# A Mamba block with experts: where the softplus logarithm lands, who drives the scan, who adds the skip term, and when z is projected

## The chip, the core and the metric

The program runs on one core of one Trainium2 chip. The metric is the device time of one execution, in microseconds (us). The kernel before took 4174.23, 4176.74 and 4176.61 us in three runs, median 4176.61 us.

Five engines work side by side and meet only at semaphores: TensorE (PE in the profile, its weight loads PEld), VectorE (DVE), ScalarE (ACT), GpSimd (POOL) and SyncE (SP), which here only issues DMAs. Each engine takes its instructions in the order in which they were written.

## The reference

x has 4 batches of 2048 tokens of 256 channels, fp32. A bidirectional Mamba layer with a residual and a layer norm comes first, then a top-2 mixture of 8 experts (and 2 null experts), again with a residual and a layer norm. What the change touches is the Mamba direction:

```python
xc = silu(causal_dwconv(xi, conv_w, conv_b))            # 512 channels, 4 taps
x_dbl = xc @ xproj_w.T                                  # dt (16), B (16), C (16)
delta = softplus(dt @ dtproj_w.T + dtproj_b)
A = -exp(A_log)
h = exp(delta[:, :, None] * A) * h + (delta * xt)[:, :, None] * B[:, None, :]   # 16 states
y = (h * C).sum(states) + D * xc
out = y * silu(z)                                       # xi, z: the halves of in_proj(x)
```

It runs forward and backward over the tokens, and both results are averaged and projected.

## The kernel before

The first part is the scan loop. It goes through 16 **units** (`NU`): one direction of one stretch of 1024 tokens. A unit has 64 **steps**, numbered j = 0 to 63 within it and s over all: 4 channel tiles of 128 channels (a **group** g, a quarter of the unit) times 16 states. Each step is one recurrence over 1024 tokens. For each step:

- ACT makes the decay, `exp(delta * A)`, three steps ahead (`make_decay`, L870), and saves the last state for the next stretch (`save_carry`, L884, in every other unit).
- The **drive**, `delta * x * B`, is made by one of three engines. By default PE spreads the row of B over 128 partitions into PSUM (`spread`, L578) and DVE multiplies it by `dx` there (`drive`, L1026). In the steps of `POOL_STEPS` GpSimd makes it in SBUF from a row loaded by DMA (L1120), and ACT writes that step's decay into PSUM (L891). In the steps of `ACT_STEPS` ACT scales eight transposed tiles of `dx` (`scale_dx`, L860) and PE turns them back into PSUM (`turn_drive`, L606); DVE then has only the scan.
- DVE scans (L1048, or L1038 where the operands change places).
- GpSimd multiplies the state by C (`weigh`, L1129), and PE adds the product up in `y_ps` by transposes (`reduce`, L616), three steps behind the spread.

The order is written out by hand: on each engine a function `unit(u, j, s)` is called for every step, and tables of step numbers say in which step each piece of side work stands. Side work for the next group is softplus: two activations from PSUM (`pre_taken`, L809 and L810), `exps` (L816), `poly` (L822, L824) and `ln` (L829) on ACT, `times_e` (L1099) on GpSimd, the minimum `soft` (L1017) on DVE, `add_soft` (L1104) and `make_dx` (L1112) on GpSimd. Side work for the next unit is the convolution by tap diagonals (`conv`, L533), SiLU, the small projections, and for a later chunk of 512 tokens the projections to xi and z (`into`, L517), copied out by ACT (L751, L761) and stored by SP.

Side products of PE go through two PSUM banks, `work[0]` and `work[1]`, in the fixed alternating order of the list `PLACE`; the next user of a bank waits until the one before has been taken. `START` places the softplus pieces at the same offsets in each group. States are kept in 4 buffers (`RING`), C rows in 6 (`CRING`), decays in 4 (`DECAYS`), drives in 2 (`u_ps`). So the scan of step s waits for GpSimd's product of step s-4, and the spread of step s waits for the scan of step s-2.

One wait is put in by hand. In the step in which DVE forms the softplus minimum from two SBUF tiles, GpSimd stands still until that is done:

```python
if j % NS == START[j // NS] + 7 and g + 1 < GROUPS:
    pool.wait_ge(soft_ready, g + 2)
```

The second part (`experts`), after the loop, gates by z, projects and runs the experts; the change leaves it alone.

Of the kernel before, what the change touches and what calls it, by code (L numbers as in the profile page):

```python
# [80 lines left out]
def bank_order():  # L81
# [5 lines left out]
    keys += [("xdbl", 0, 0), ("xdbl", 0, 1), ("turn_b", 0, 0), ("pre", 0, 0), ("pre", 0, 1)]  # L87
    keys += [("turn", 3, 0), ("turn", 3, 1)] + [("xi", 3, m) for m in range(CT)]
    for u in range(NU):
        v, q = later(u), front_of(u)  # L90
        keys += [("z", u + 3, 3)] if u > 0 and real(u + 3) else []
        for k in range(CT):
            keys += [("turn_dx", CT * u + k, h) for h in (0, 1)]
            keys += [("pre", CT * u + k + 1, h) for h in (0, 1)] if CT * u + k + 1 < GROUPS else []
            if k < 2 and v is not None:
                keys += [("conv", v, c) for c in (range(CONVS_FIRST) if k == 0 else range(CONVS_FIRST, 2 * CT))]
            if k == 2:
                keys += [("turn", q, 0), ("turn", q, 1)]
                keys += [("xdbl", v, 0), ("xdbl", v, 1), ("turn_b", v, 0)] if v is not None else []
        keys += [("xi", q, m) for m in range(CT)] if real(q) else []  # L100
        keys += [("z", q, m) for m in range(len(z_steps(q)))]
# [1559 lines left out]
```

## Time and profile before

| what | us |
|---|---|
| median of three runs | 4176.61 |
| the profiled execution, its own time | 4176.69 |
| its span, first to last instruction | 4174.9 |
| span up to the first scan | 110.13 |
| first scan's start to last scan's end | 3287.34 |
| what follows the last scan | 777.43 |

The profiled execution's own time is 1.8 us longer than its span. Busy time is the union of an engine's instructions in a stretch; neighbours overlap slightly at their ends, so a mean duration times a count can exceed the busy time. A busy PE isn't PE at its peak.

### The profile page before, as it was taken

To read this page: it belongs to the slowest core of one execution; us is meant where nothing else is said; L and a number is where in the kernel's file an instruction comes from. 1 tells how busy PE (TensorE), PEld (TensorE's weight loads), DVE (VectorE), ACT (ScalarE), POOL (GpSimd) and SP (SyncE) were. 2 spreads that over 40 slices of the span, in tenths; PEclk is the share of its full clock that TensorE was granted. 3 is DMA by queue.
4 is the path that set the end of the run, shared out by engine and by line. 5 is a ranking of instruction groups with operands and counts; after the bars stand their busy time and mean duration, and the time that the engine had idled before them with its cause. 6 is when DMAs were issued, how large, how long until landed. Compare 5 with 4: busy or idle time off the path is not lost. (4 is left out here: it accounts for less than half of the span.)

```text
span 4174.9 us, 53023 instructions
## 1 busy us (share of the span) xinstructions
PE 3512.3 (84%) x17024; PEld 2255.9 (54%) x17248; DVE 3720.8 (89%) x3203; ACT 2794.6 (67%) x4986; POOL 3196.2 (77%) x1485
## 2 busy tenths in 40 slices
PE   7888888888888888888888888878787769999998
PEld 3555555555555555555555555555555545555554
DVE  0999999999999999999999999999999966666666
ACT  4787888878887888788878887878787741111110
POOL 1899999999999999999999999999999950000000
PEclk9999999999999999999999999999998889999999
DMA  4566667676667676766676767665666661211110
GB/s 141 189 231 213 225 222 249 224 236 205 238 207 235 221 251 217 239 212 238 213 232 223 250 210 239 213 221 202 233 207 218 202 212 56 91 61 61 70 57 16
DMA packets 346257, 801.61 MB, mean 192 GB/s; under 512 B 32216, under 2 KB 159712, under 8 KB 340736
## 3 DMA queue, kind: packets, MB, share of 16 engines
q1 hardware_dynamic: 345984, 798.34, 56.5%
q8 instruction: 127, 2.08, 0.2%
q14 instruction: 146, 1.20, 0.1%
HBM read 718.54 MB, written 79.69 MB: 191 GB/s over the span
## 5 line engine op out<-in xcount | busy, mean ns | idle before, releaser
L1129 POOL TENSOR_TENSOR c_sb<-state,c_sb 128x1024 f32<-128x1024 f32 x1024 | 2399.6, 2368 | 152.5 <-DVE series L1017 78.9
L616 PEld LDWEIGHTS y_ps<-ident,c_sb 128*128 128x128 f32 x8192 | 1003.1, 148 | 485.5 <-issue 333.6
L870 ACT ACTIVATE decay<-delta,neg_a 128x1024 f32<-128x1024 f32 x896 | 1021.8, 1141 | 282.3 <-DVE state L1048 278.7
L616 PE MATMUL y_ps<-ident,c_sb 128*128 128x128 f32 x8192 | 1136.7, 286 | 60.1 <-POOL c_sb L1129 58.8
L1048 DVE TENSOR_TENSOR_SCAN state<-decay,carry,u_ps 128x1024 f32<-128x1024 f32 x448 | 1042.9, 2342 | 13.3 <-PE u_ps L606 1.3
L1048 DVE TENSOR_TENSOR_SCAN state<-decay,u_ps 128x1024 f32<-128x1024 f32 x448 | 1017.3, 2282 | 18.4 <-PE u_ps L606 6.5
L1026 DVE TENSOR_TENSOR u_ps<-dx,u_ps 128x1024 f32<-128x1024 f32 x672 | 811.8, 1208 | 29.2 <-PE u_ps L578 29.0
L578 PE MATMUL u_ps<-parts,row_sel 128*128 128x512 bf16 x1121 | 397.5, 423 | 236.9 <-DVE state L1048 190.2
L1321 POOL TENSOR_SCALAR rs<-mv 128x4 f32<-128x4 f32 x32 | 7.3, 229 | 719.9 <-DVE mv L1494 719.9
L860 ACT ACTIVATE dxs<-dxT,bT 128x128 f32<-128x128 f32 x1792 | 546.0, 391 | 0.0
L1392 PE MATMUL pE<-w_exp,x1T 128*128 128x512 f32 x1024 | 473.5, 612 | 40.3 <-DVE v L1578 40.3
L533 PE MATMUL work<-win,tap_diag 128*128 128x512 f32 x1024 | 504.1, 605 | 0.0
L1578 DVE SCALAR_TENSOR_TENSOR v<-pE,cw,v 128x256 f32<-128x256 f32 x512 | 247.1, 483 | 166.6 <-PE pE L1392 148.2
L606 PE MATMUL u_ps<-ident,dxs 128*128 128x128 f32 x1792 | 243.6, 280 | 163.7 <-ACT dxs L860 135.1
L1392 PEld LDWEIGHTS pE<-w_exp,x1T 128*128 128x128 f32 x1024 | 193.0, 195 | 265.7 <-issue 191.7
L606 PEld LDWEIGHTS u_ps<-ident,dxs 128*128 128x128 f32 x1792 | 199.2, 143 | 214.1 <-issue 154.9
L1120 POOL TENSOR_TENSOR decay<-decay,dx 128x1024 f32<-128x1024 f32 x128 | 303.3, 2370 | 0.1
L578 PEld LDWEIGHTS u_ps<-parts,row_sel 128*128 128x128 bf16 x1344 | 113.8, 104 | 340.8 <-DVE state L1048 228.7
L884 ACT ACTIVATE carry<-state 128x1 f32<-128x1 f32 x512 | 100.8, 197 | 260.9 <-DVE state L1048 259.5
L517 PE MATMUL work<-xnT,w_in 128*128 128x512 f32 x512 | 253.0, 622 | 17.4 <-ACT io L751 9.9
L533 PEld LDWEIGHTS work<-win,tap_diag 128*128 128x128 f32 x1024 | 193.1, 197 | 134.2 <-issue 107.3
L1451 ACT ACTIVATE cwT<-pT 8x512 f32<-8x512 f32 x16 | 9.4, 587 | 365.3 <-PE pT L1414 365.3
(134 smaller groups left out, 3985.6 us busy)
## 6 DMA issues: line engine op xcount, KB each, us to landing
c_sb<-bc_rows SPq DMA_DIRECT2D x1024, 512.0 KB, 5.9
decay<-bc_rows SPq DMA_DIRECT2D x128, 512.0 KB, 3.9
win<-xi_all SPq DMA_DIRECT2D x24, 1030.0 KB, 7.8
xi_all<-io SPq DMA_DIRECT2D x64, 256.0 KB, 3.5
y_half<-ys SPq DMA_DIRECT2D x64, 256.0 KB, 7.6
z_all<-io SPq DMA_DIRECT2D x64, 256.0 KB, 4.8
y_fwd<-y_half SPq DMA_DIRECT2D x64, 256.0 KB, 6.4
y_all<-ys SPq DMA_DIRECT2D x64, 256.0 KB, 7.5
```

The lines of the kernel that those rows point to most:

```text
L517: last = nc.tensor.matmul(bank(key)[:, :], w_in[:, k, at:at + P], xnT[:, k, :], start=(k == 0), stop=(k == KC - 1))
L533: last = nc.tensor.matmul(bank(key)[:, :], tap_diag[:, m, k, :], win[:, h, m, at:at + T], start=(k == 0), stop=(k == TAPS - 1))
L578: last = nc.tensor.matmul(u_ps[s % 2][:, half(h)], row_sel[:, n:n + 1].to_broadcast([P, P]), parts[:, u % 2, half(h)], start=True, stop=True)
L606: last = nc.tensor.transpose(u_ps[s % 2][:, tile(t)], dxs[:, k % 2, tile(t)], ident[:, :])
L616: last = nc.tensor.matmul(y_ps[:, k * P:(k + 1) * P], c_sb[:, r % CRING, k * P:(k + 1) * P], ident[:, :], is_transpose=True, start=(n == 0 ...
L860: last = nc.scalar.activation(dxs[:, k % 2, tile(t)], dxT[:, tile(t)], ACT.Copy, scale=bT[:, u % 2, t, n:n + 1])
L870: nc.scalar.activation(decay[:, s % DECAYS, :], delta[:, g % 2, :], ACT.Exp, scale=neg_a[:, unit_of(u)[2], m, n:n + 1]).then_inc(decay_rea ...
L1026: nc.vector.tensor_tensor(out=u_ps[s % 2][:, :], in0=dx[:, g % 2, :], in1=u_ps[s % 2][:, :], op=ALU.mult).then_inc(drive_done, 1)
L1048: nc.vector.tensor_tensor_scan(state[:, s % RING, way], decay[:, s % DECAYS, way], u_ps[s % 2][:, way], first, ALU.mult, ALU.add).then_inc ...
L1120: nc.gpsimd.tensor_tensor(out=decay[:, s % DECAYS, :], in0=decay[:, s % DECAYS, :], in1=dx[:, g % 2, :], op=ALU.mult).then_inc(pool_drive_ ...
L1129: nc.gpsimd.tensor_tensor(out=c_sb[:, s % CRING, :], in0=state[:, s % RING, :], in1=c_sb[:, s % CRING, :], op=ALU.mult).then_inc(hc_ready, 1)
L1392: last = nc.tensor.matmul(pE[m % BANKS][:, :], x1T[:, slot, k, t * P:(t + 1) * P], w_exp[:, k, e * 2 * DM:(e + 1) * 2 * DM], start=(k == 0 ...
```

## The change

- `ACT_STEPS` grows from 14 to 21 steps of a unit, `POOL_STEPS` shrinks from 8 to 7, and both are placed anew; DVE's own drives go from 42 to 36 in 64 steps. In ACT's `unit` the scaling for a later step stands first instead of late.
- The logarithm is written as two halves into the two `work` banks, which thereby take two more places per group in `PLACE`. DVE's minimum reads them from there, as two instructions of 512 columns. GpSimd's wait for the minimum in `weigh` is gone; `add_soft` waits for the two banks to be free. `logs` in SBUF is gone.
- The skip term `D * xc` was a scaled copy by ACT (`skips`, L836) and eight transposes by PE (L624). Now PE multiplies tiles of `xc` by a diagonal of D, made by DVE ahead of the loop. `take_y` takes over the wait for the stores of `ys`.
- All four z projections of a chunk stand in the next unit, at steps 0, 1, 6 and 9 (before: three at 58, 60, 62 and one at step 0 of the next), with ACT's copies in the same steps and SP's stores three steps behind.
- `START` gives way to tables of absolute steps, one entry per group, and `CONV`, `TURN_AT`, `TURN_B_AT` and `XI_AT` shift by a few steps.

```diff
-POOL_STEPS = (2, 6, 18, 22, 34, 38, 50, 55)
-ACT_STEPS = (9, 11, 13, 15, 25, 29, 31, 41, 43, 46, 58, 60, 61, 63)
+POOL_STEPS = (2, 15, 20, 24, 35, 49, 53)
+ACT_STEPS = (7, 8, 10, 12, 21, 23, 26, 27, 30, 31, 36, 40, 42, 44, 46, 47, 54, 55, 60, 62, 63)
...
-START = (1, 1, 1, 2)
...
+POLY_AT = (3, 20, 36, 55)
+TIMES_AT = (4, 20, 36, 55)
+LN_AT = (6, 21, 37, 56)
+SOFT_AT = (7, 22, 39, 57)
+ADD_AT = (7, 26, 40, 56)
...
-XI_AT = (54, 55, 56, 57)
-Z_AT = (58, 60, 62)
+XI_AT = (56, 59, 59, 60)
+Z_AT = ()
+Z_NEXT_AT = (0, 1, 6, 9)
...
+                claims += [(LN_AT[k], 9, ("ln", g + 1, h)) for h in (0, 1)]
...
+        keys += [key for at, rank, key in sorted(claims, key=lambda claim: claim[:2])]
...
 def add_skip(g):
-                    pe.wait_ge(skip_made, g + 1)
+                    u, m = divmod(g, CT)
+                    if g == 0:
+                        pe.wait_ge(s_diags, 3)
                     for k in range(TC // P):
-                        nc.tensor.matmul(y_ps[:, k * P:(k + 1) * P], ys[:, k * P:(k + 1) * P], ident[:, :], is_transpose=True,
-                                         start=False, stop=False, skip_group_check=True)
+                        last = nc.tensor.matmul(y_ps[:, tile(k)], xc[:, u % 2, m, tile(k)], skip_diag[:, unit_of(u)[2], m, :],
+                                                start=False, stop=False, skip_group_check=True)
+                    last.then_inc(skip_added, 1)
...
 def ln(g):
                     act.wait_ge(e_ready, g + 1)
-                    nc.scalar.activation(logs[:, :], ebuf[:, :], ACT.Ln, bias=1.0).then_inc(log_ready, 1)
-
-                def skips(g):
-
-                    u, m = divmod(g, CT)
-                    act.wait_ge(xc_done, u + 1)
-                    wait(act, y_stored, 32 * g)
-                    nc.scalar.activation(ys[:, :], xc[:, u % 2, m, :], ACT.Copy, scale=skip[:, unit_of(u)[2], m:m + 1]).then_inc(skip_made, 1)
+                    for h in (0, 1):
+                        key = ("ln", g, h)
+                        wait(act, free_sem(key), PLACE[key] // 2)
+                        nc.scalar.activation(bank(key)[:, :], ebuf[:, half(h)], ACT.Ln, bias=1.0).then_inc(bank_full[PLACE[key] % 2], 1)
...
 def unit(u, j, s):
                     v, q, g, o = later(u), front_of(u), CT * u + j // NS, j % NS
+                    if s + 2 < STEPS and act_driven(s + 2):
+                        scale_dx(s + 2)
...
 def soft(g):
                     dve.wait_ge(series_ready, g + 1)
-                    dve.wait_ge(log_ready, g + 1)
-                    nc.vector.scalar_tensor_tensor(out=series[:, :], in0=logs[:, :], scalar=LOG_MARGIN, in1=series[:, :],
-                                                   op0=ALU.add, op1=ALU.min).then_inc(soft_ready, 1)
+                    for h in (0, 1):
+                        key = ("ln", g, h)
+                        full(dve, key)
+                        last = nc.vector.scalar_tensor_tensor(out=series[:, half(h)], in0=bank(key)[:, :], scalar=LOG_MARGIN, in1=series[:, half(h)],
+                                                              op0=ALU.add, op1=ALU.min).then_inc(free_sem(key), 1)
...
+                for t in range(2 * CT):
+                    last = nc.vector.tensor_scalar(skip_diag[:, t // CT, t % CT, :], ident[:, :], skip[:, t // CT, t % CT:t % CT + 1], None, ALU.mult)
+                last.then_inc(s_diags, 1)
...
 def add_soft(g):
-                    pool.wait_ge(soft_ready, g + 1)
+                    freed(pool, ("ln", g, 0))
+                    freed(pool, ("ln", g, 1))
...
 def weigh(u, j, s):
-                    if j % NS == START[j // NS] + 7 and g + 1 < GROUPS:
-                        pool.wait_ge(soft_ready, g + 2)
```

How the instructions stand now. First ACT in the second quarter of a unit without carries, around its softplus pieces; before (`dxs` is the scaled drive, `u_ps` a decay in PSUM, `xc` a convolution copied out, `ys<-xc,skip` the skip term):

```order
L891 ACTIVATE u_ps<-delta,neg_a 128x1024
L870 ACTIVATE decay<-delta,neg_a 128x1024
L822 ACTIVATE series<-ebuf,series_b 128x1024
L824 ACTIVATE series<-series 128x1024
L870 ACTIVATE decay<-delta,neg_a 128x1024
L829 ACTIVATE logs<-ebuf 128x1024
L771 ACTIVATE xc<-work 128x512
L870 ACTIVATE decay<-delta,neg_a 128x1024
L860 ACTIVATE dxs<-dxT,bT 128x128 x8
L870 ACTIVATE decay<-delta,neg_a 128x1024
L836 ACTIVATE ys<-xc,skip 128x1024
```

and now, from the polynomial of the same quarter to the second drive behind the logarithm:

```order
L849 ACTIVATE series<-ebuf,series_b 128x1024
L851 ACTIVATE series<-series 128x1024
L883 ACTIVATE dxs<-dxT,bT 128x128 x8
L796 ACTIVATE xc<-work 128x512
L859 ACTIVATE work<-ebuf 128x512 x2
L893 ACTIVATE decay<-delta,neg_a 128x1024
L915 ACTIVATE u_ps<-delta,neg_a 128x1024
L893 ACTIVATE decay<-delta,neg_a 128x1024
L883 ACTIVATE dxs<-dxT,bT 128x128 x8
L893 ACTIVATE decay<-delta,neg_a 128x1024
L883 ACTIVATE dxs<-dxT,bT 128x128 x8
```

The logarithm goes to `work` in two halves and has one scaled drive between the polynomial and itself; two more drives follow close behind, and the skip copy is gone.

PE at the start of a unit of the backward direction, before (`work<-xnT,w_in` is a piece of z, `work<-ident,dx` the transposes of dx, `work<-rows,w_dt` the softplus input):

```order
L578 MATMUL u_ps<-parts,row_sel 128x512 x2
L517 MATMUL work<-xnT,w_in 128x512 x2
L616 MATMUL y_ps<-ident,c_sb 128x128 x8
L578 MATMUL u_ps<-parts,row_sel 128x512 x2
L597 MATMUL work<-ident,dx 128x128 x4
L616 MATMUL y_ps<-ident,c_sb 128x128 x8
L597 MATMUL work<-ident,dx 128x128 x4
```

and now:

```order
L597 MATMUL u_ps<-parts,row_sel 128x512 x2
L536 MATMUL work<-xnT,w_in 128x512 x2
L586 MATMUL work<-rows,w_dt 128x512
L635 MATMUL y_ps<-ident,c_sb 128x128 x8
L597 MATMUL u_ps<-parts,row_sel 128x512 x2
L536 MATMUL work<-xnT,w_in 128x512 x2
L616 MATMUL work<-ident,dx 128x128 x4
L635 MATMUL y_ps<-ident,c_sb 128x128 x8
L586 MATMUL work<-rows,w_dt 128x512
```

The first quarter begins with two pieces of z and the softplus input already in step 0; two more pieces of z follow in steps 6 and 9.

## Rows read from the trace of the kernel before

**Rows 1.** The page's first part: busy time, share of the span, instructions.
```profile
PE 3512.3 (84%) x17024; PEld 2255.9 (54%) x17248; DVE 3720.8 (89%) x3203; ACT 2794.6 (67%) x4986; POOL 3196.2 (77%) x1485
```
**Rows 2.** Three stages: length, each engine's busy time (instructions), PE clock, DMA share, GB/s.
```profile
0.00:110.13 110.13, 82.96 (x203) 37.50 (x204) 9.53 (x37) 53.87 (x107) 17.01 (x29) 0.91 0.45 139
110.13:3397.47 3287.34, 2729.74 (x14437) 1819.62 (x14660) 3218.97 (x1758) 2637.47 (x4767) 3135.33 (x1378) 0.93 0.66 223
3397.47:4174.90 777.43, 699.59 (x2384) 398.74 (x2384) 492.28 (x1409) 103.29 (x113) 43.84 (x79) 0.95 0.19 69
```
**Rows 3.** GpSimd by line: busy, mean ns; idle before, and what ended it.
```profile
L1129 POOL TENSOR_TENSOR c_sb<-state,c_sb 128x1024 f32<-128x1024 f32 x1024 | 2399.6, 2368 | 152.5 <-DVE series L1017 78.9 <-DVE state L1048 70.5 <-DMA c_sb<-bc_rows 2.9
L1120 POOL TENSOR_TENSOR decay<-decay,dx 128x1024 f32<-128x1024 f32 x128 | 303.3, 2370 | 0.1
```
**Rows 4.** DVE by line, same columns.
```profile
L1048 DVE TENSOR_TENSOR_SCAN state<-decay,carry,u_ps 128x1024 f32<-128x1024 f32 x448 | 1042.9, 2342 | 13.3 <-PE u_ps L606 1.3
L1048 DVE TENSOR_TENSOR_SCAN state<-decay,u_ps 128x1024 f32<-128x1024 f32 x448 | 1017.3, 2282 | 18.4 <-PE u_ps L606 6.5
L1026 DVE TENSOR_TENSOR u_ps<-dx,u_ps 128x1024 f32<-128x1024 f32 x672 | 811.8, 1208 | 29.2 <-PE u_ps L578 29.0
...
L1038 DVE TENSOR_TENSOR_SCAN state<-u_ps,carry,decay 128x1024 f32<-128x1024 f32 x64 | 149.1, 2329 | 6.4 <-POOL decay L1120 6.4
L1038 DVE TENSOR_TENSOR_SCAN state<-u_ps,decay 128x1024 f32<-128x1024 f32 x64 | 145.4, 2272 | 10.2 <-POOL decay L1120 10.2
L1017 DVE SCALAR_TENSOR_TENSOR series<-logs,series 128x1024 f32<-128x1024 f32 x64 | 126.0, 1969 | 64.2 <-POOL series L1099 64.2
...
L1476 DVE SCALAR_TENSOR_TENSOR v<-xr,pO 128x512 f32<-128x512 f32 x32 | 20.7, 685 | 26.5 <-PE pO L1357 15.8 <-issue 9.7
```
**Rows 5.** Timeline of DVE in one unit: start, length, instruction.
```profile
1381.52 1.21 DVE L1026 TENSOR_TENSOR u_ps<-dx,u_ps 128x1024 f32<-128x1024 f32 x1
1382.76 4.47 DVE L1048 TENSOR_TENSOR_SCAN state<-decay,u_ps 128x1024 f32<-128x1024 f32 x2
...
1422.67 2.63 DVE L1017 SCALAR_TENSOR_TENSOR series<-logs,series 128x1024 f32<-128x1024 f32 x1
```
**Rows 6.** Timeline of GpSimd around that softplus minimum.
```profile
1421.85 2.36 POOL L1129 TENSOR_TENSOR c_sb<-state,c_sb 128x1024 f32<-128x1024 f32 x1
1425.47 4.68 POOL L1129 TENSOR_TENSOR c_sb<-state,c_sb 128x1024 f32<-128x1024 f32 x2 [1.25 <-DVE series L1017]
```
**Rows 7.** ACT by line.
```profile
L860 ACT ACTIVATE dxs<-dxT,bT 128x128 f32<-128x128 f32 x1792 | 546.0, 391 | 0.0
...
L849 ACT ACTIVATE dxT<-work 128x512 f32<-128x512 f32 x128 | 74.7, 584 | 0.0
...
L836 ACT ACTIVATE ys<-xc,skip 128x1024 f32<-128x1024 f32 x64 | 72.9, 1139 | 0.0
...
L829 ACT ACTIVATE logs<-ebuf 128x1024 f32<-128x1024 f32 x64 | 66.7, 1042 | 0.0
```
**Rows 8.** PE by line; an fp32 matmul that isn't a transpose has two records.
```profile
L578 PE MATMUL u_ps<-parts,row_sel 128*128 128x512 bf16 x1121 | 397.5, 423 | 236.9 <-DVE state L1048 190.2 <-DVE state L1038 36.5 <-issue 1.5
L517 PE MATMUL work<-xnT,w_in 128*128 128x512 f32 x512 | 253.0, 622 | 17.4 <-ACT io L751 9.9 <-ACT xnT L743 7.5
L606 PE MATMUL u_ps<-ident,dxs 128*128 128x128 f32 x1792 | 243.6, 280 | 163.7 <-ACT dxs L860 135.1 <-DVE state L1048 27.9
...
L1357 PE MATMUL pO<-w_out,yg 128*128 128x256 f32 x512 | 117.3, 388 | 6.0 <-DVE yg L1485 6.0
...
L624 PE MATMUL y_ps<-ident,ys 128*128 128x128 f32 x512 | 66.4, 273 | 0.0
...
L1375 PE MATMUL pG<-w_gate,x1T 128*128 128x10 f32 x256 | 31.3, 260 | 0.7 <-ACT x1T L1444 0.7
```
**Rows 9.** One unit's second quarter, columns as in rows 2.
```profile
1393.15:1445.55 52.40, 45.83 (x236) 29.44 (x238) 51.12 (x30) 41.51 (x79) 50.17 (x24) 0.97 0.57 188
```
**Rows 10.** Timeline of ACT: the end of that quarter's SiLU.
```profile
1448.85 1.28 ACT L948 ACT_TABLE_LOAD   x1
```

More of the change, by code:

```diff
@@ L68, in real, with z_pieces @@
     return q < NCH
-def z_steps(q):
-    return Z_AT if real(q) else Z_LATE_AT
+def z_pieces(u):
+    own = [(front_of(u), m, at) for m, at in enumerate(Z_AT if real(front_of(u)) else Z_LATE_AT)]
+    rest = [(u + FRONT - 1, m + len(Z_AT), at) for m, at in enumerate(Z_NEXT_AT)] if u > 0 and real(u + FRONT - 1) else []
+    return rest, own
 def later(u):
@@ L90, in bank_order @@
         v, q = later(u), front_of(u)
-        keys += [("z", u + 3, 3)] if u > 0 and real(u + 3) else []
+        rest, own = z_pieces(u)
+        claims = [(at, 0, ("z", p, m)) for p, m, at in rest]
         for k in range(CT):
[L93 to L101, printed above, removed]
+            g = CT * u + k
+            claims += [(DX_AT[k][h], 1, ("turn_dx", g, h)) for h in (0, 1)]
+            if g + 1 < GROUPS:
+                claims += [(PRE_AT[k][h], 2, ("pre", g + 1, h)) for h in (0, 1)]
+                claims += [(LN_AT[k], 9, ("ln", g + 1, h)) for h in (0, 1)]
+        if v is not None:
+            claims += [(p, 3, ("conv", v, c)) for p, c, which in CONV if which[0] == 0]
+            claims += [(XDBL_AT, 7, ("xdbl", v, 0)), (XDBL_AT + 4, 7, ("xdbl", v, 1)), (TURN_B_AT, 8, ("turn_b", v, 0))]
+        claims += [(TURN_AT, 4, ("turn", q, h)) for h in (0, 1)]
+        claims += [(XI_AT[m], 5, ("xi", q, m)) for m in range(CT)] if real(q) else []
+        claims += [(at, 6, ("z", p, m)) for p, m, at in own]
+        keys += [key for at, rank, key in sorted(claims, key=lambda claim: claim[:2])]
     return {key: i for i, key in enumerate(keys)}
@@ L461, in unit @@
                             store_xi(3, m)
-                    if u > 0 and real(u + 3):
-                        if j == 1:
-                            store_z(u + 3, 2)
-                        if j == 3:
-                            store_z(u + 3, 3)
+                    rest, own = z_pieces(u)
+                    for p, m, at in rest:
+                        if j == at + 3:
+                            store_z(p, m)
+                    if u > 0 and real(q - 1):
+                        for m in range(CT):
+                            if j + SPU == XI_AT[m] + 3:
+                                store_xi(q - 1, m)
+                    if u > 0:
+                        for p, m, at in z_pieces(u - 1)[1]:
+                            if j + SPU == at + 3:
+                                store_z(p, m)
                     if j == 8 and v is not None:
@@ L651, in pieces @@
                             into("xi", q, m, (0, 1))
-                    for m, at in enumerate(z_steps(q)):
+                    for p, m, at in own:
                         if j == at:
-                            into("z", q, m, (0, 1))
+                            into("z", p, m, (0, 1))
                     if v is not None:
@@ L930, in unit @@
                             xi_taken(q, m)
-                    for m, at in enumerate(z_steps(q)):
+                    for p, m, at in own:
                         if j == at:
-                            z_taken(q, m)
+                            z_taken(p, m)
                     if v is not None:
```

98 lines of the change are left out of this document (54 added, 44 removed), and 3 rows, old and new, of the table CONV.

## The prediction

> **What bounds the kernel now.** I read the page's busy shares first [rows 1]: DVE 89%, and nobody at 100%. That is a mean over stages with different limits, so the three stages come next [rows 2]. Ahead of the first scan lie 110.1 us, behind the last 777.4 us; neither holds anything that the change costs or saves. In the 3287.3 us between, DVE is busy 3219.0 us (97.9%) and GpSimd 3135.3 us (95.4%), with PE at 2729.7 (83%) and ACT at 2637.5 (80%). So two engines are nearly full, and the second stands 84 us behind the first: taking work from DVE alone soon meets GpSimd.
>
> Then I read why each of the two is idle. GpSimd, by line [rows 3]: of its 152.5 us before `weigh`, 78.9 end with DVE's softplus minimum, 63 times 1.25 us [rows 6], which is the wait written by hand; 70.5 end with a scan and 2.9 with a C row's DMA. DVE, by line [rows 4]: 77 us over the five rows of scans and drives, split between late spreads, late ACT drives and late GpSimd drives; the 64.2 us before the minimum are one wait ahead of the loop. By the stage's row its idle is 3287.3 - 3219.0 = 68.4 us, which I use.
>
> The minimum itself shows a second cost. It has 1.97 us on average [rows 4], and in the timeline one begins at 1422.67 and ends at 1425.30, while GpSimd's product runs to 1424.21 [rows 5, 6]: only the last 1.09 us are its own work, before that it stands behind GpSimd. DVE's drives, which read one operand from SBUF and one from PSUM, keep a mean of 1.21 us with GpSimd almost always at work beside them [rows 4].
>
> **The change, part by part.** All sums are for the stage of 3287.3 us, against the profiled execution's own time of 4176.69 us, which is the median of the runs (4176.61) to within 0.1 us.
>
> Drives off DVE: 6 of a unit, 96 in 16 units. A drive takes its scan's start back by 1381.52 to 1382.76 = 1.24 us [rows 5]: DVE loses 96 x 1.24 = 119.0 us.
>
> The minimum from PSUM: 63 of the 64 stand in the loop. Two instructions of 512 columns; the nearest row is the same operation of that size with one operand in PSUM, 0.685 us [rows 4], so 1.37 instead of 1.97 us: 63 x 0.60 = 37.8 us less. Bounds: were each half held behind GpSimd as the whole is now (1.97 - 1.09 = 0.88 us), two would take 2 x (0.685 + 0.88) = 3.13 us, 73 us more than before; at best each half is half of 1.09, or 1.09 in all, 55 us less. I take 1.37, since the drives' row shows an operation of this mix that isn't held. The Trainium skill's "Advanced Engine Details and Errata", section "Miscellaneous Facts" (GPSIMD Details), has GpSimd share a read and a write interface with DVE and conflict with DVE instructions that take two SBUF inputs; the minimum has two before and one after, and by that rule the hold goes.
>
> DVE then needs 3219.0 - 119.0 - 37.8 = 3062.2 us, and 3130.6 with all of its present idle.
>
> GpSimd loses one drive per unit, 16 x 2.37 = 37.9 us [rows 3], and the hand-made wait, 78.9 us. Busy it needs 3135.3 - 37.9 = 3097.4; with the rest of its present idle (3287.3 - 3135.3 - 78.9 = 73.1) 3170.5 us. That is 40 us above DVE: GpSimd sets the pace. Its 117 us of gain is what I count, and not DVE's 157.
>
> ACT gains 112 drives (7 per unit) at 546.0/224 = 2.44 us [rows 7], 273 us. It loses the skip copies, 72.9 us. Two half logarithms at the row of a 512-column copy, 2 x 0.584, against 1.042: 64 x 0.126 = 8 us more. Bounds: each half exactly half of the present one, nothing; each as dear as the whole, 64 x 1.042 = 67 us. I take 8, since that row has the size and the same bank on one side. ACT: 2637.5 + 273.0 - 72.9 + 8 = 2845.6, 90% of 3170.5. Hidden on average; cover 325 us. The scaling for a step stands two steps ahead of it as before, but now in front of that step's carry and decays, which wait for a scan: it starts as soon as ACT is free.
>
> PE: 112 transposed drives at 243.6/224 = 1.09 us, 121.8 more; 96 spreads at 397.5/560 = 0.71 us, 68.1 less [rows 8]. The skip: eight matmuls that aren't transposes, so 16 records of 128 columns. No such row exists; per record the busy time is 0.122 us at 10 columns and 0.229 at 256 [rows 8], in proportion 0.173 at 128. So 2.77 us (bounds 1.95 and 3.66) for 66.4/64 = 1.04 now: 64 x 1.73 = 111 us. PE: 2729.7 + 121.8 - 68.1 + 111 = 2894, 91%; hidden, cover 276 us. The granted clock is left at the stage's 0.93 [rows 2].
>
> The Trainium skill's "FP8 and Floating Point Precision", section "Matmul Precision" (TensorE Precision Notes), has true fp32 take four passes; were the old skip's 1.04 us one pass, the new one would be 4.15 us a group and PE at 2982 us or 94%. The mean would still cover it, but late feeders become likelier, and no row here has a matmul of this shape to decide.
>
> z moved: the same 16 matmul pairs, copies and stores in another quarter. On PE three pieces (each 4 records, 1.98 us) leave the last quarter of a unit for the first; on SP four stores of 256 KB go out at steps 3, 4, 9 and 12, behind waits for ACT's copies of three steps earlier, so that the C row queued behind each isn't held; the 2.9 us that GpSimd waits for C rows today [rows 3] say that SP has room. DMA share is 0.66 [rows 2], bytes fall by 16 B rows. Xi's stores go two or three steps later; the window that needs the last of them is loaded 8 steps into the next unit. I cost this at nothing in the sum; its price is in the rival below. Eight diagonals more are made by DVE ahead of the loop, where it is busy 9.5 of 110.1 us [rows 2]: nothing.
>
> New waits: PE's next user of a `work` bank waits until DVE has taken the logarithm; behind it in PE's queue stand the reduce of that step and the next spread. GpSimd's `add_soft` waits for the same, at a step where GpSimd has its own backlog.
>
> Sum: 4176.7 - (3287.3 - 3170.5) = 4176.7 - 116.8 = 4059.9 us. I forecast **4060 us**; this lets DVE idle 108 us instead of 68, all of it waiting for GpSimd's products through the four state buffers, and GpSimd keep the idle that it has outside the hand-made wait.
>
> **Rivals.**
>
> GpSimd saturates. If it lags DVE throughout, its 73 us of waiting for scans vanish, and then DVE with its present idle is the later: 3130.6, time 4176.7 - 156.7 = 4020. For it: a bounding engine with a queue in front doesn't wait. Against: the margin of 40 us in 3170 is 0.6 us a group, and any late ACT or PE stage uses it.
>
> The feeders come late by quarters. The mean hides it: in the second quarter of a unit ACT is busy 41.5 of 52.4 us [rows 9], and of its SiLU another 1450.13 - 1445.55 = 4.6 us falls behind the window [rows 10]. There the change puts six drives where three stood: 46.1 + 3 x 2.44 - 1.14 + 0.13 = 52.4 us of work in a quarter that is to last 3170.5/64 = 49.5. PE's first quarter: 2729.7/64 = 42.7 on average, plus 2.6 for its share of drives, spreads and skip, plus three z, 5.9: 51.2 of 49.5. If neither excess is absorbed by the next quarter, a unit is longer by 2.9 + 1.7 us, 74 us in all, time 4134; ACT's alone 46 us, time 4106. Against: the decays stand three steps ahead, about 9 us, and the fourth quarter is light on both.
>
> The hold stays. The change then doesn't do what it says on DVE: 63 minima at 3.13 instead of 1.37 us put DVE at 3173 + 68 = 3241, time 4131.
>
> Slower than before: the banks chain the engines. ACT's logarithm stands one step ahead of DVE's minimum in three quarters of four, where two steps lay between, and with a scaled drive of 2.44 us in the step before it. If the logarithm comes late by L, DVE stands, PE's bank claim stands, and the drives behind it too. 0.6 us a group is free, so a lateness of 0.6 + 116.8/64 = 2.4 us in every group eats the gain; the price beyond is 64 us per us. With one drive and the two halves late (2.44 + 1.17 = 3.6 us) the time is 4060 + 64 x 3.0 = 4252. Against: ACT keeps 3170.5 - 2845.6 = 325 us of idle, 5 us a group, so it should not run a whole step late in four quarters of four.
>
> **How the numbers follow.** GpSimd bound with its idle 0.58, time 4060 (its own range 4040 to 4085, by 20 us of DVE or GpSimd idle more or less); saturated 0.14 (4020); feeders late 0.18 (4095 to 4134); hold stays 0.05 (4131); slower 0.05 (4252). The range 4015 to 4120 leaves out the slow rival, the hold, four tenths of the late feeders and a quarter of the saturated case. About 8 us (0.2%) is what a measurement of this kernel can tell from no change. Faster by more than that: the first four but for a tail of 0.02 that ends close to no change, 0.93; same 0.02; slower 0.05.
>
> **What the profile would show.** Right: GpSimd's idle before `weigh` has no rows released by DVE's minimum, and its share of the loop is 97% or more; the minimum is two instructions of about 0.69 us each; DVE's idle grows and is released by GpSimd's product; the loop is near 3170 us. Wrong: halves that differ with GpSimd's phase (the hold); DVE's drives and scans released by PE or ACT for more than 130 us in all (late feeders); PE's idle before `work` released by the minimum (banks). A skip record above 0.23 us would break the PE term. The forecast falls as a whole if DVE's loss per removed drive isn't 1.24 us, or if the stage behind the loop, 777.4 us, changes.

## The result and the profile after

The changed kernel takes 4073.9 us (median of 4 runs, 4072.2 to 4083.7) where the kernel before took 4176.0 beside it: a ratio of 0.976 [0.975, 0.977]. The forecast was 4060, with 4015 to 4120 as its range. The profiled execution has 4073.5 us, 103.2 less than the one of before.

The same three stages as in [rows 2], cut at DVE's first scan and behind its last one. The columns are those of [rows 2].

```profile
0.00:113.50 113.50, 82.07 (x198) 36.49 (x199) 11.15 (x47) 54.27 (x108) 16.98 (x29) 0.89 0.44 135
113.50:3296.02 3182.52, 2766.45 (x15875) 1958.76 (x15873) 3068.89 (x1725) 2830.40 (x5662) 3098.84 (x1362) 0.95 0.67 228
3296.02:4071.70 775.68, 701.78 (x2395) 400.85 (x2393) 491.93 (x1408) 103.29 (x113) 43.74 (x78) 0.95 0.19 70
```

The loop lost 3287.3 - 3182.5 = 104.8 us, the stage ahead of it grew by 3.4, the one behind it lost 1.8. In the loop GpSimd is now busy 97.4% of the time and DVE 96.4%. Each stands still for about as long as the forecast allowed (GpSimd 83.7 us, 73 forecast; DVE 113.6, 108 forecast). What they stand still for is another matter.

DVE by line, the columns of [rows 3]: the drives that DVE makes itself, the two groups of scans behind GpSimd's drives, and the minimum. They answer to [rows 4].

```profile
L1054 DVE TENSOR_TENSOR u_ps<-dx,u_ps 128x1024 f32<-128x1024 f32 x576 | 697.9, 1212 | 60.9 <-PE u_ps L597 59.7
...
L1066 DVE TENSOR_TENSOR_SCAN state<-u_ps,carry,decay 128x1024 f32<-128x1024 f32 x56 | 130.7, 2334 | 10.8 <-issue 8.5 <-POOL decay L1152 1.9
L1066 DVE TENSOR_TENSOR_SCAN state<-u_ps,decay 128x1024 f32<-128x1024 f32 x56 | 127.3, 2273 | 10.8 <-issue 9.1 <-POOL decay L1152 1.3
L1045 DVE SCALAR_TENSOR_TENSOR series<-work,series 128x512 f32<-128x512 f32 x128 | 81.4, 678 | 66.2 <-POOL series L1130 65.1
```

There are 96 drives fewer, with 811.8 - 697.9 = 113.9 us. The minimum is two pieces of 0.678 us, 1.36 us in all, where it was 1.97.

GpSimd by line, against [rows 3]: its product with C has no rows any more that end with DVE's minimum.

```profile
L1159 POOL TENSOR_TENSOR c_sb<-state,c_sb 128x1024 f32<-128x1024 f32 x1024 | 2397.9, 2373 | 68.5 <-DVE state L1076 68.0
```

Now DVE's waits inside the loop alone: the waiting line, who released it, us in total, times, longest. First before, then after.

```profile
DVE u_ps L1026 <- PE u_ps L578: 19.9, 30, 1.3
DVE state L1038 <- POOL decay L1120: 16.6, 24, 0.9
DVE state L1048 <- PE u_ps L606: 7.8, 20, 0.8
```

```profile
DVE u_ps L1054 <- PE u_ps L597: 47.1, 86, 1.9
DVE state L1076 <- PE u_ps L625: 18.0, 28, 1.0
DVE state L1066 <- issue: 17.6, 16, 1.2
DVE state L1066 <- POOL decay L1152: 3.2, 12, 0.5
DVE series L1045 <- POOL series L1130: 2.6, 8, 0.7
```

These waits went from 44.3 to 88.5 us in all. Spreads (L597) and turned drives (L625), both PE's, account for 37 us of the growth. The row `<- issue` names no releaser: once a unit, 16 times, the scan of step 24, whose drive GpSimd makes, waits about 1.1 us. The timelines of the engines show for what:

```profile
1182.01 1.10 ACT L915 ACTIVATE u_ps<-delta,neg_a 128x1024 f32<-128x1024 f32 x1
1184.30 2.38 POOL L1152 TENSOR_TENSOR decay<-decay,dx 128x1024 f32<-128x1024 f32 x1
1186.77 2.35 DVE L1066 TENSOR_TENSOR_SCAN state<-u_ps,carry,decay 128x1024 f32<-128x1024 f32 x1 [1.16 <-issue]
```

ACT's decay for the scan is ready at 1183.11, GpSimd's drive at 1186.68, and the scan starts 0.09 us later. In all 16 cases the scan starts 0.08 to 0.10 us behind the end of that drive, with ACT's decay done at least 2.6 us before. So this wait is GpSimd's too, and its part rose from 16.6 to 23.4 us (17.6 + 3.2 + 2.6). The prediction had said that DVE would stand behind GpSimd's products, through the state buffers; not one row does. What DVE waits for at GpSimd are drives and, for 2.6 us, the product by e.

PE itself, by line: the skip matmuls cost 124.8/64 = 1.95 us a group.

```profile
L597 PE MATMUL u_ps<-parts,row_sel 128*128 128x512 bf16 x1152 | 358.8, 394 | 73.1 <-DVE state L1076 70.3 <-DVE state L1066 1.5
...
L645 PE MATMUL y_ps<-skip_diag,xc 128*128 128x128 f32 x1024 | 124.8, 275 | 0.0
```

How a PE that is busy 87% of the loop comes late is seen at the start of a unit, in PE's timeline (start, length, instruction):

```profile
1305.48 1.95 PE L645 MATMUL y_ps<-skip_diag,xc 128*128 128x128 f32 x16
1307.26 0.59 PE L597 MATMUL u_ps<-parts,row_sel 128*128 128x512 bf16 x2
1307.69 1.88 PE L536 MATMUL work<-xnT,w_in 128*128 128x512 f32 x4
1309.51 1.12 PE L586 MATMUL work<-rows,w_dt 16*128 16x512 f32 x2
1310.56 1.09 PE L635 MATMUL y_ps<-ident,c_sb 128*128 128x128 f32 x8
1311.48 0.59 PE L597 MATMUL u_ps<-parts,row_sel 128*128 128x512 bf16 x2
```

and in DVE's beside it:

```profile
1308.01 1.21 DVE L1054 TENSOR_TENSOR u_ps<-dx,u_ps 128x1024 f32<-128x1024 f32 x1
1309.25 2.29 DVE L1076 TENSOR_TENSOR_SCAN state<-decay,u_ps 128x1024 f32<-128x1024 f32 x1
1312.12 1.23 DVE L1054 TENSOR_TENSOR u_ps<-dx,u_ps 128x1024 f32<-128x1024 f32 x1 [0.58 <-PE u_ps L597]
```

Between two spreads stand a z piece, a step-size piece (the softplus input, L586) and a reduction. From the start of one spread to the start of the next PE needs 4.2 us, where DVE's drive and scan take 3.5. PE stands still nowhere here. Its head start (with two `u_ps` buffers it can run two steps ahead of DVE) is gone before that: behind the skip of step 63 the first of the two spreads ends at 1307.85, 0.16 us ahead of the drive that needs it. DVE waits 0.58 us for the second.

### The profile page after: what moved, and what is told of

Read it like the earlier page. It is cut to its first block and busy times, and to the rows that moved or that the text cites. A ratio compares the mean times of both kernels' runs of the same rounds, so it can differ in the third digit from the quotient of the medians.

```text
span 4071.7 us, 57029 instructions
## 1 busy us (share of the span) xinstructions
PE 3550.3 (87%) x18464; PEld 2396.1 (59%) x18464; DVE 3572.0 (88%) x3179; ACT 2988.0 (73%) x5882; POOL 3159.6 (78%) x1469
## 5 line engine op out<-in xcount | busy, mean ns | idle before, releaser
L635 PEld LDWEIGHTS y_ps<-ident,c_sb 128*128 128x128 f32 x8192 | 975.9, 146 | 412.3 <-issue 245.3
L635 PE MATMUL y_ps<-ident,c_sb 128*128 128x128 f32 x8192 | 1109.5, 282 | 58.1 <-POOL c_sb L1159 55.8
L1076 DVE TENSOR_TENSOR_SCAN state<-decay,carry,u_ps 128x1024 f32<-128x1024 f32 x456 | 1058.1, 2339 | 20.0 <-PE u_ps L625 9.2
L883 ACT ACTIVATE dxs<-dxT,bT 128x128 f32<-128x128 f32 x2688 | 819.4, 390 | 3.1
L1054 DVE TENSOR_TENSOR u_ps<-dx,u_ps 128x1024 f32<-128x1024 f32 x576 | 697.9, 1212 | 60.9 <-PE u_ps L597 59.7
L625 PE MATMUL u_ps<-ident,dxs 128*128 128x128 f32 x2688 | 395.5, 295 | 213.3 <-DVE state L1076 140.0
L625 PEld LDWEIGHTS u_ps<-ident,dxs 128*128 128x128 f32 x2688 | 332.2, 152 | 275.8 <-DVE state L1076 207.5
L597 PE MATMUL u_ps<-parts,row_sel 128*128 128x512 bf16 x1152 | 358.8, 394 | 73.1 <-DVE state L1076 70.3
L1152 POOL TENSOR_TENSOR decay<-decay,dx 128x1024 f32<-128x1024 f32 x112 | 265.4, 2369 | 0.8 <-DMA decay<-bc_rows 0.7
L1130 POOL TENSOR_TENSOR series<-series,ebuf 128x1024 f32<-128x1024 f32 x64 | 151.7, 2370 | 80.3 <-ACT series L851 80.0
L597 PEld LDWEIGHTS u_ps<-parts,row_sel 128*128 128x128 bf16 x1152 | 108.9, 101 | 125.3 <-DVE state L1076 92.6
```

Of the source, the lines that this page charges most:

```text
L597: last = nc.tensor.matmul(u_ps[s % 2][:, half(h)], row_sel[:, n:n + 1].to_broadcast([P, P]), parts[:, u % 2, half(h)], start=True, stop=True)
L625: last = nc.tensor.transpose(u_ps[s % 2][:, tile(t)], dxs[:, k % 2, tile(t)], ident[:, :])
L635: last = nc.tensor.matmul(y_ps[:, k * P:(k + 1) * P], c_sb[:, r % CRING, k * P:(k + 1) * P], ident[:, :], is_transpose=True, start=(n == 0 ...
L883: last = nc.scalar.activation(dxs[:, k % 2, tile(t)], dxT[:, tile(t)], ACT.Copy, scale=bT[:, u % 2, t, n:n + 1])
L1054: nc.vector.tensor_tensor(out=u_ps[s % 2][:, :], in0=dx[:, g % 2, :], in1=u_ps[s % 2][:, :], op=ALU.mult).then_inc(drive_done, 1)
L1076: nc.vector.tensor_tensor_scan(state[:, s % RING, way], decay[:, s % DECAYS, way], u_ps[s % 2][:, way], first, ALU.mult, ALU.add).then_inc ...
```

## Experiments

All times are medians; the kernel before is run on the same chip in each set (4178.4, 4176.4, 4178.2 and 4178.8 us in the four sets, 4176.0 beside the changed kernel, so a difference to the changed kernel's 4073.9 is uncertain by some 3 us for that alone).

**The drives, undone.** The step tables of before, all else as changed.

```diff
-POOL_STEPS = (2, 15, 20, 24, 35, 49, 53)
+POOL_STEPS = (2, 6, 18, 22, 34, 38, 50, 55)
-ACT_STEPS = (7, 8, 10, 12, 21, 23, 26, 27, 30, 31, 36, 40, 42, 44, 46, 47, 54, 55, 60, 62, 63)
+ACT_STEPS = (9, 11, 13, 15, 25, 29, 31, 41, 43, 46, 58, 60, 61, 63)
```

> The changed kernel with the drives shared out as before (14 steps of a unit by ACT, 8 by GpSimd); the rest as changed. Theory (GpSimd paces the loop: its 3098.8 us busy and 83.7 idle make the 3182.5): DVE gets 96 drives back at 1.24 us and needs 3188 us busy, GpSimd 3137, so DVE becomes the bound: loop 3188 plus 68 to 114 us of idle, time 4148 to 4193. Rival (late feeders, ACT and PE, set the loop): ACT is 273 us lighter, DVE's idle falls well below 68 us, time 4105 to 4140.

Measured 4215.4 us, a ratio of 1.009 [1.007, 1.011]: above both ranges and slower than before, although the cheaper minimum is in. DVE by line:

```profile
L1076 DVE TENSOR_TENSOR_SCAN state<-decay,u_ps 128x1024 f32<-128x1024 f32 x448 | 1015.8, 2282 | 45.0 <-PE u_ps L625 33.3
L1054 DVE TENSOR_TENSOR u_ps<-dx,u_ps 128x1024 f32<-128x1024 f32 x672 | 813.9, 1211 | 60.9 <-PE u_ps L597 59.8
```

The 96 drives come back with 813.9 - 697.9 = 116.0 us, and the turned drives that PE delivers late hold the scans in the loop for 59.2 us instead of 18.0. Less the 17.6 us of waiting at step 24, which is no GpSimd drive here, that makes 140; the time rose by 141.5. The old tables don't suit the new order of the pieces.

**The logarithm and the minimum, undone.** Log in SBUF, one minimum of 1024 columns, GpSimd's wait for it back.

```diff
-nc.scalar.activation(bank(key)[:, :], ebuf[:, half(h)], ACT.Ln, bias=1.0)
+nc.scalar.activation(logs[:, :], ebuf[:, :], ACT.Ln, bias=1.0)
...
+if j == SOFT_AT[j // NS] and g + 1 < GROUPS:
+    pool.wait_ge(soft_ready, g + 2)
```

> The changed kernel with the logarithm in SBUF, the minimum there in one piece, and GpSimd's wait for it put back. Theory (GpSimd paces): its wait of 1.25 us returns 63 times on the path, plus 79 us, time about 4153; DVE alone would give plus 38 us, 4112. Rival (late feeders set the loop): what GpSimd and DVE lose stands beside idle time they have anyway, time 4074 to 4095, and a little less than that if the PSUM banks held by the logarithm cost PE something.

Measured 4120.9 us, 0.986 [0.984, 0.988]: 47 us above the changed kernel, between the two ranges. The minimum:

```profile
L1042 DVE SCALAR_TENSOR_TENSOR series<-logs,series 128x1024 f32<-128x1024 f32 x64 | 158.5, 2477 | 70.0 <-POOL series L1127 66.3 <-ACT logs L858 3.7
```

It takes 2.48 us here, so DVE has 77 us more to do, and GpSimd again waits for it (49.7 us). Of these two costs, 127 us together, little more than a third becomes time.

**The same without GpSimd's wait.** Only the last two lines of that diff left out, so that the minimum may run beside a GpSimd product.

> undo_soft (log in SBUF, one minimum of 1024 columns from SBUF; 4120.9) without GpSimd's wait for the minimum, so that the minimum may run beside a GpSimd product. Theory (the two share an interface to SBUF while both of DVE's inputs lie there): the minimum's record grows from 2.48 to 3.2 us or more, or the product beside it does, and the time stays at 4105 to 4130. Rival (nothing is shared; the gain of the log in PSUM was only the wait that it made needless): the minimum stays at 2.5 us, the products at 2.37, and the 50 us of GpSimd's idle go: 4072 to 4092.

Measured 4150.3 us, 0.994 [0.991, 0.998]: another 29 us slower, beyond the range of the theory but on its side. The runs scatter, 4136.7 to 4167.4, but all lie above those of undo_soft (4116.9 to 4128.0). The minimum grew to 3.02 us on average and 7.98 at most, where its shortest record is 1.20. One of the long ones in DVE's timeline, and GpSimd beside it:

```profile
390.15 7.84 DVE L1042 SCALAR_TENSOR_TENSOR series<-logs,series 128x1024 f32<-128x1024 f32 x1
```

```profile
389.91 2.39 POOL L1155 TENSOR_TENSOR c_sb<-state,c_sb 128x1024 f32<-128x1024 f32 x1
392.23 2.38 POOL L1148 TENSOR_TENSOR decay<-decay,dx 128x1024 f32<-128x1024 f32 x1
394.54 2.37 POOL L1155 TENSOR_TENSOR c_sb<-state,c_sb 128x1024 f32<-128x1024 f32 x1
400.33 2.35 POOL L1155 TENSOR_TENSOR c_sb<-state,c_sb 128x1024 f32<-128x1024 f32 x1 [3.42 <-DVE state L1073]
```

DVE's instruction lies through three GpSimd instructions, two products with C and a drive, until GpSimd has run out of scans to work on at 396.91, and ends 1.08 us later. The wait by hand limits this: in undo_soft, with the wait, the longest minimum is 5.69 us. So taking the wait away alone costs time; having the log in PSUM is what makes it needless.

**The skip, undone.** The product by ACT and eight transposes by PE, as before.

```diff
-last = nc.tensor.matmul(y_ps[:, tile(k)], xc[:, u % 2, m, tile(k)], skip_diag[:, unit_of(u)[2], m, :], ...
+nc.tensor.matmul(y_ps[:, k * P:(k + 1) * P], ys[:, k * P:(k + 1) * P], ident[:, :], is_transpose=True, ...
...
+nc.scalar.activation(ys[:, :], xc[:, u % 2, m, :], ACT.Copy, scale=skip[:, unit_of(u)[2], m:m + 1]).then_inc(skip_made, 1)
```

> The changed kernel with the skip term as before: a scaled copy on ACT (73 us in all) and eight transposes on PE (1.04 us a group in place of 1.95). Theory (GpSimd paces, ACT has 350 us idle): no change, 4074 within 8 us. Rival (ACT is late by quarters): ACT's 1.14 us a group come straight on top, 4074 plus up to 73 us, about 4110 to 4147.

Measured 4058.9 us, 0.971 [0.969, 0.973]: 15 us faster than the changed kernel, outside both ranges. This part of the change costs time. ACT took 73 us more and hid them, PE had 1.04 instead of 1.95 us to do at each of the 64 places, and DVE's drives wait 20 us less:

```profile
L1060 DVE TENSOR_TENSOR u_ps<-dx,u_ps 128x1024 f32<-128x1024 f32 x576 | 697.0, 1210 | 41.2 <-PE u_ps L597 40.6
```

**The skip, moved.** PE's diagonals as changed, at other steps; the same work on every engine.

```diff
-SKIP_AT = (14, 31, 43, 63)
+SKIP_AT = (7, 22, 38, 57)
```

> The changed kernel (4073.9) with the skip term by PE's diagonals at steps 7, 22, 38 and 57 of a unit instead of 14, 31, 43 and 63: the same work on every engine. Theory (undo_skip's 15 us are PE's lateness at the places where the skip stood in front of a spread or behind other pieces): at steps without another piece most of it goes, 4055 to 4066, and DVE's idle before the drives falls from 47 in the loop towards undo_skip's 28. Rival (PE's added 60 us count wherever they stand): 4069 to 4080.

Measured 4055.8 us, 0.971 [0.970, 0.973]: the lower end of the theory's range. DVE's waits in the loop:

```profile
DVE u_ps L1054 <- PE u_ps L597: 36.8, 56, 1.8
DVE state L1066 <- issue: 17.4, 16, 1.2
DVE state L1066 <- POOL decay L1152: 14.4, 26, 1.0
DVE state L1076 <- PE u_ps L625: 10.5, 19, 1.0
```

PE's part fell from 65.1 to 47.3 us. Some of that DVE now waits for GpSimd (33.9 us, the row `<- issue` included, instead of 23.4). GpSimd's own idle in the loop fell from 83.7 to 68.4 us, and the loop with it, from 3182.5 to 3167.7; in undo_skip the two are 68.8 and 3168.8. So the 15 us of the run before weren't the price of PE's longer skip as such, but of that skip at the steps where it stood: 14 has a convolution piece too, 43 a small projection (L564), 31 a turned drive behind another convolution piece, and 63 lies ahead of the z and step-size pieces shown above. Which of the four steps costs how much wasn't taken apart.

**z, undone.** Three pieces back to steps 58, 60 and 62 of the unit, one at the start of the next.

```diff
-Z_AT = ()
-Z_NEXT_AT = (0, 1, 6, 9)
+Z_AT = (58, 60, 62)
+Z_NEXT_AT = (0,)
```

> The changed kernel with three of the four z projections back in the last quarter of their own unit (steps 58, 60, 62) and one at step 0. Theory (GpSimd paces): no change, 4074 within 8 us. Rival (PE is late in the first quarter because of z): DVE's waits for spreads there go, up to 27 us less, about 4047; or PE and ACT are late in the last quarter instead, up to 30 us more.

Measured 4167.1 us, 0.997 [0.996, 0.998]: 93 us slower than the changed kernel, and both expectations missed. Nearly all that the change gained is lost by three matmul pieces at another place. PE's timeline around step 58:

```profile
1323.33 0.60 PE L597 MATMUL u_ps<-parts,row_sel 128*128 128x512 bf16 x2
1327.41 3.78 PE L536 MATMUL work<-xnT,w_in 128*128 128x512 f32 x4 [3.48 <-DVE series L1045]
1330.98 1.92 PE L635 MATMUL y_ps<-ident,c_sb 128*128 128x128 f32 x8
1332.69 1.03 PE L597 MATMUL u_ps<-parts,row_sel 128*128 128x512 bf16 x2
```

and that stretch by engine (PE, PEld, DVE, ACT, POOL; then PE's granted clock):

```profile
1318.00:1323.50 5.50, 5.50 (x36) 3.96 (x35) 5.46 (x4) 5.47 (x6) 5.50 (x4) 1.00 0.73 271
1327.40:1333.60 6.20, 6.19 (x15) 3.59 (x16) 4.04 (x3) 3.98 (x8) 5.83 (x4) 0.50 0.05 19
1333.60:1340.00 6.40, 6.40 (x28) 3.75 (x27) 4.63 (x3) 3.40 (x10) 3.85 (x2) 1.00 0.58 154
```

The z piece wants a `work` bank that the logarithm of step 56 filled, and waits 3.48 us until DVE's minimum has emptied it. Behind it in PE's queue stand the reduction and the next spread. The clock granted to PE was 1.00 before and is 0.50 (1.2 of 2.4 GHz) for the 6.2 us after, so the z piece takes 3.78 instead of 1.88 us and the reduction 1.92 instead of 1.04. DVE's next drive comes 2.29 us late, a scan 1.57 us, the drive after it 2.39 us.

**z and the logarithm, both undone.** This tells apart whether z is late because of the bank or because the last quarter is full.

> Log in SBUF with GpSimd's wait as in the kernel before, and z projected at steps 58, 60 and 62 as before; tables and skip as changed. To be read beside undo_soft (4120.9) and undo_z (4167.1). Theory (bank chain): in undo_z the z pieces were late because the log of step 56 holds the work banks until DVE's minimum, PE stands 3.5 us per unit behind it and its clock falls. With the log out of the banks the z pieces at 58 to 62 cost nothing: 4106 to 4136. Rival (the z pieces crowd the last quarter by themselves, beside ScalarE's drives at 60, 62, 63): the 93 us of undo_z stand here too, 4190 to 4220.

Measured 4164.3 us, 0.997 [0.996, 0.998], between theory and rival. The four kernels form a square:

| | z in the first quarter | z at 58 to 62 | z's price |
|---|---|---|---|
| log in PSUM | 4073.9 | 4167.1 | 93 |
| log in SBUF | 4120.9 | 4164.3 | 43 |

So 43 us of z's price is there without any shared bank, and some 50 only when the logarithm lies in the same banks. PE's waits in the loop agree on the second part: in undo_z its `work` pieces wait 40.9 and 15.4 us for the minimum, in the changed kernel 14.1, and with both undone there is no such row. Where the 43 us come from wasn't isolated by a run. The traces show two candidates. With both undone DVE waits for PE 95 us in the loop, 61 in undo_soft, and PE's z pieces wait 15.2 us for ACT to empty a bank. And GpSimd waits 16.5 us for C rows that come late by DMA (19.7 us in undo_z), where undo_soft has 0.7 and the changed kernel none. The square also says that the log in PSUM is worth 47 us with z moved and nothing measurable without: -3 us, where the runs of undo_soft_and_z reach from 4145 to 4171.

Undone one by one, the four parts cost 141.5 us (drives), 47 (logarithm), -15 (skip) and 93 (z), 267 in all, where the whole change gains 102. The parts lean on each other, so these prices don't add up.

**Which engine sets the pace.** GpSimd's product by e and its sum on half of the columns (half of the softplus correction left out):

```diff
-nc.gpsimd.tensor_tensor(out=series[:, :], in0=series[:, :], in1=ebuf[:, :], op=ALU.mult)
+nc.gpsimd.tensor_tensor(out=series[:, half(0)], in0=series[:, half(0)], in1=ebuf[:, half(0)], op=ALU.mult)
```

> The changed kernel with GpSimd's product by e and sum of softplus on half of the columns (half of the softplus correction is left out): GpSimd has about 150 us less to do in the loop, 2950 of it. Theory (GpSimd is the bound, DVE close behind with the waits that PE causes): the loop falls to DVE's busy 3069 plus the 80 us of its idle that PE and ScalarE release, 3150, so 4035 to 4050. Rival 1 (PE's lateness sets the pace, GpSimd only follows): no gain, 4066 to 4080. Rival 2 (DVE's idle is GpSimd's doing after all, as the prediction had it): it goes with the load, loop 3080 to 3110, 3970 to 4005.

Measured 4051.1 us, 0.970 [0.969, 0.972], 23 us less; within 1.1 us of the theory's upper end and far from the rivals. GpSimd's idle before its product says where its 140 us went:

```profile
L1159 POOL TENSOR_TENSOR c_sb<-state,c_sb 128x1024 f32<-128x1024 f32 x1024 | 2399.0, 2370 | 156.0 <-DVE state L1076 154.7 <-DMA c_sb<-bc_rows 0.6
```

It now waits 155 us for scans, and DVE still waits 47.3 us for spreads, 47.1 in the changed kernel. The loop takes 3160.8 us, of which DVE is busy 3066.5 and idle 94.3: with GpSimd out of the way, that is DVE's own floor behind PE.

Then a load added to DVE: one GpSimd drive fewer, on the faster form of the skip (`POOL_STEPS = (2, 15, 20, 24, 49, 53)`).

> The changed kernel with the skip term made as before (undo_skip, 4058.9) and one GpSimd drive fewer: step 35 is given back to DVE. GpSimd falls by 16 x 2.37 = 38 us, DVE grows by 16 x 1.22 = 20. Theory (GpSimd is the bound in undo_skip): the loop goes to DVE's 3066 + 20 and some 70 of idle, 3156, that is 4038 to 4054. Rival (DVE with its waits sets the pace): the 20 us come on top, 4072 to 4085.

Measured 4077.5 us, 0.977 [0.975, 0.978]: 18.6 us above undo_skip for 16 drives, 1.17 us each. The rival held: DVE's load goes into the time in full, although GpSimd lost 37 us.

And a load taken from DVE: a 22nd ACT drive, at step 14, once on undo_skip and once on skip_moved (`ACT_STEPS = (7, 8, 10, 12, 14, 21, ...)`).

> undo_skip (4058.9) with one ScalarE drive more, at step 14, taken from DVE: DVE does 16 x 1.22 = 20 us less, ScalarE 16 x 2.44 = 39 more (2933 of it in the loop), GpSimd the same 3100. Theory (DVE with its waits sets the pace, as skip_old_six_pool showed upwards): 4036 to 4048. Rival (GpSimd, 97.8% busy, is the floor): 4052 to 4062. Third (ScalarE, late at step 14, makes DVE wait): above 4062.

> skip_moved and the ScalarE drive at step 14 together: ScalarE 2870, DVE 3049, GpSimd 3099, PE 2774 of the loop. Theory (DVE paces and the skip is cheap at its new places): the sum of both effects, 4074 - 12 - 17, so 4037 to 4053. Rival (GpSimd is the floor): 4052 to 4066, no better than skip_moved alone by more than 6.

Measured 4062.1 us (0.972 [0.971, 0.974]) and 4063.4 (0.973 [0.971, 0.975]): no gain from DVE's 20 us less, if anything a loss of 3 to 8. The first shows what came instead:

```profile
DVE state L1072 <- issue: 28.8, 22, 1.7
DVE u_ps L1060 <- PE u_ps L597: 27.3, 40, 1.9
DVE state L1072 <- POOL decay L1158: 25.2, 39, 1.4
```

The scans behind GpSimd's drives wait 54 us, 34 in undo_skip, and here too each of the 22 scans of the row `<- issue` starts within 0.5 us behind the end of GpSimd's drive, with ACT's decay ready 2.6 us before or earlier. So it is GpSimd that DVE now waits for: GpSimd's 3100 us of work and 69 of idle in the loop are those of undo_skip (3100 and 69), and what DVE no longer does became its idle (123.0 us instead of 103.8). That is the rival's floor.

Last, a load taken from GpSimd and not given to DVE: on skip_moved, the drive of step 15 goes from GpSimd to ACT.

```diff
-POOL_STEPS = (2, 15, 20, 24, 35, 49, 53)
+POOL_STEPS = (2, 20, 24, 35, 49, 53)
-ACT_STEPS = (7, 8, 10, 12, 21, 23, ...
+ACT_STEPS = (7, 8, 10, 12, 15, 21, 23, ...
```

> skip_moved (4055.8) with the drive of step 15 moved from GpSimd to ScalarE: GpSimd 16 x 2.37 = 38 us less (3061 of the loop), DVE the same 3069 (its scan takes 2.3 us behind either), ScalarE 39 more (2869), PE 16 x 1.04 = 17 more. Theory (GpSimd and DVE are equal bounds: a load taken from one alone gains a third at most, as light_pool's 23 of 150 and skip_moved_act_22's nothing showed): 4043 to 4054. Rival 1 (GpSimd alone is the floor by now): most of the 38 us, 4018 to 4035. Rival 2 (PE, 96% busy in the first quarter of a unit, gets late with the 1.04 us at step 15): 4057 to 4075.

Measured 4045.4 us, 0.969 [0.967, 0.970], the best of all versions; but its five runs are three at 4043.6 to 4045.4 and two at 4054.8 and 4055.9, so against skip_moved the gain is up to 10 us and not settled. The theory had allowed a third of the 38 us.

## Why the prediction was right or wrong, step by step

*Drives at 1.24 us.* Right in size: 113.9/96 = 1.19 us of busy time each by the rows, 1.17 us of time each in skip_old_six_pool.

*The minimum at 1.37 us, no hold.* Right: two of 0.678, the shortest 0.661 and the longest 0.693, so none is held. (The 1.09 us taken for the old minimum's own work is too little, as the shortest of its 64 records has 1.22; only the bounds use it.) The rule of the Trainium skill's "Advanced Engine Details and Errata", "Miscellaneous Facts" (GPSIMD Details), that GpSimd conflicts with DVE instructions of two SBUF inputs, agrees with both sides here: 0.661 to 0.693 us with one input in PSUM, up to 7.98 with two in SBUF. What [rows 5] did not show is how long a hold may get: through three GpSimd instructions in the case shown above.

*GpSimd's load 3097.4 and its wait.* Right: 3098.8, and the wait of 78.9 is gone.

*GpSimd sets the pace, DVE's idle grows behind it.* The sizes came out, the mechanism only in part. GpSimd's side holds: it is as full as forecast, and a load taken from DVE alone buys nothing (the 22nd ACT drive). DVE's side does not. Its idle was to grow by waiting for GpSimd's products through the four state buffers; it waits for no product with C, but 65.1 us for PE and 23.4 for GpSimd's drives and product by e. And DVE was to need 3130.6 us with the idle that it had before; in light_pool, with GpSimd 134 us lighter, it needs 3160.8. So GpSimd's margin of 40 us over DVE hardly exists: DVE and GpSimd are joint bounds here. A load added to DVE costs all, a load taken from either alone gives little.

*PE at 2894 us.* Oversized by 128: it was 2766. The skip came out at its lower bound, 0.122 us a record and 1.95 a group instead of 2.77, which is 52 us. Not foreseen at all were the step-size pieces, 49 us less at their new steps (PE by line in the loop, before and after):

```profile
L567 PE MATMUL work<-rows,w_dt 16*128 16x512 f32 x252 | 185.0, 821 | 9.2 <-ACT dxT L849 8.6
```

```profile
L586 PE MATMUL work<-rows,w_dt 16*128 16x512 f32 x250 | 135.6, 643 | 2.6 <-ACT delta L837 2.5
```

The reductions lost 28 (1134.6 to 1106.5), while turned drives gained 152 instead of 122 and spreads lost 39 instead of 68, 59 us the other way (the trace of before has 1121 of the 1344 records that 672 spreads should leave, so that their 68 and 39 us are not firm). All lines of the loop together rose by 89 us where the terms had 165; PE's busy time, in which records that overlap count once, rose by 37 only. The last 52 us are thus owed to the method, as far as the records go: the terms were added to a busy time that isn't the sum of its lines.

The Trainium skill's "FP8 and Floating Point Precision", "Matmul Precision" (TensorE Precision Notes), with its four passes for true fp32 and the old transposes taken as one pass, gave an estimate of 4.15 us; the trace shows 1.95 against 1.04, a ratio of 1.9 and not 4, so the old transposes can't be taken as one pass. How many passes either takes, no run here shows.

*The skip is hidden, cover 276 us.* Wrong: put at nothing, it costs 15 to 18 us by undo_skip and skip_moved. The cover was a mean over the loop, while PE's head start on DVE is two steps. The rival "late feeders by quarters" named the mechanism and overpriced it at 74 us; DVE's waits for PE stayed at 65.1 us, below the 130 that the prediction set as its sign.

*z costed at nothing.* Wrong as a step. The move wasn't neutral, but a condition for the rest: left where it was, it costs 93 us, some 50 of it through the bank claim that the slow rival described, with the minimum as the release. The logarithm itself wasn't late, as that rival had it: in the case shown above DVE's minimum starts at 1326.69, and PE's z piece, which could have started at 1323.93, stands behind it. What claims a bank behind step 56 in PE's queue, in the order of before beside the new one, tells it beforehand. In the changed kernel PE waits 14.7 us for the minimum, the prediction's own sign of this chain.

*Stages outside the loop unchanged.* Missed by 3.4 us ahead of it. There PE's next transposes wait for the first group's minimum, in PE's timeline:

```profile
99.25 1.94 PE L524 MATMUL work<-ident,state 128*128 128x128 f32 x8 [8.01 <-DVE series L1045]
```

*The sum.* 4073.5 - 4059.9 = 13.6 us: GpSimd's idle 10.6 and load 1.4 more in the loop, 3.4 ahead of it, 1.8 less behind it. The near hit rests on the two loads, and there is luck in it: PE's lateness raised what DVE needs to 3160.8 us, just below GpSimd's 3170.5; with a later PE the sum from GpSimd would have missed. The skip, put at nothing, cost 15 to 18 us, as much as the whole miss. The errors at z and at PE's size didn't enter the sum, since z was moved and PE's mean wasn't the limit.

## What to carry to other kernels

When two engines each fill 96% of a loop, work out both loads and don't count what is taken from one alone in full: here 20 us taken from DVE gave nothing, 140 taken from GpSimd 23, and 38 at most 10. Look for the remaining time in the engine that feeds them: place its long pieces at steps where nothing else stands between two deliveries. A mean load says nothing on that, since a head start of two steps is all the cover there is. Where a buffer gets a new tenant, list who claims it next and what is queued behind that claim; a piece of work moved "for free" may be what makes the new tenant affordable. Where a profile names no releaser, compare the start with what the instruction needs: the 17.6 us without a name were GpSimd's drive.
